# A graph network's node perceptrons: two tiles of nodes side by side, weights twice on the diagonal

### What does this kernel compute?

```python
# layer 0, after the two sums over edges
flow_total = jnp.concatenate([fwd_agg, bwd_agg], axis=1)      # [nodes, 64]
return relu(relu(flow_total @ W1n + b1n) @ W2n + b2n)         # 64 -> 64 -> 32
...
# layer 3
h = _gcn_conv(X, W1, b1, src, dst, norm, inv_deg, n_nodes)    # 32 -> 64
h = _gcn_conv(h, W2, b2, src, dst, norm, inv_deg, n_nodes)    # 64 -> 32
return relu(h)
```

### Which lines change?

A turn still takes four tiles. Two tiles now lie side by side and are transposed at once, so that the second tile's features land on the partitions under the first's. The first weights stand twice on the diagonal of a matrix of twice the size, zeros beside them, the second weights too; both are zeroed by VectorE and then loaded by two transfers each, and so is the bias. The first product has 250 columns, the second two pieces with 64 output columns each.

```diff
+            PAIRS = QUAD // 2
-                w1_s = sb(f"w1_{tag}", [k, H], c=c)
-                w2_s = sb(f"w2_{tag}", [H, D], c=c)
+                w1_s = sb(f"w1_{tag}", [2 * k, 2 * H], c=c)
+                w2_s = sb(f"w2_{tag}", [2 * H, 2 * D], c=c)
...
-                        sp.dma_start(w1_s[:, :], w1).then_inc(w_in, DMA)
-                        sp.dma_start(w2_s[:, :], w2).then_inc(w_in, DMA)
-                        sp.dma_start(b1_s[:, :], b1.rearrange("(h o) -> h o", o=1)).then_inc(w_in, DMA)
+                        sp.wait_ge(s_zero, 2)
+                        for n in range(2):
+                            at = slice(n * H, (n + 1) * H)
+                            sp.dma_start(w1_s[n * k:(n + 1) * k, at], w1).then_inc(w_in, DMA)
+                            sp.dma_start(w2_s[at, n * D:(n + 1) * D], w2).then_inc(w_in, DMA)
+                            sp.dma_start(b1_s[at, :], b1.rearrange("(h o) -> h o", o=1)).then_inc(w_in, DMA)
...
+                        nc.vector.memset(w1_s[:, :], 0.0).then_inc(s_zero, 1)
+                        nc.vector.memset(w2_s[:, :], 0.0).then_inc(s_zero, 1)
...
-                                nc.vector.tensor_copy(feat[u % 2][:, :], p_t[u % 2][:, 0:QUAD * LANES]).then_inc(s_feat, 1)
+                                nc.vector.tensor_copy(feat[u % 2][:, :], p_t[u % 2][:, 0:PAIRS * LANES]).then_inc(s_feat, 1)
...
-                                nc.scalar.activation(hid[u % 2][:, :], p_h[u % 2][:, 0:QUAD * LANES], fn, bias=b1_s[:, 0:1]).then_inc(s_act, 1)
+                                nc.scalar.activation(hid[u % 2][:, :], p_h[u % 2][:, 0:PAIRS * LANES], fn, bias=b1_s[:, 0:1]).then_inc(s_act, 1)
...
-                                for q in range(QUAD):
-                                    last = nc.tensor.transpose(p_t[u % 2][:, q * LANES:(q + 1) * LANES], cols[u % 2][:, q, :], identity[0:LANES, 0:LANES])
+                                for q in range(PAIRS):
+                                    last = nc.tensor.transpose(p_t[u % 2][:, q * LANES:(q + 1) * LANES],
+                                                               cols[u % 2][:, 2 * q:2 * q + 2, :].rearrange("p q f -> p (q f)"), identity[0:LANES, 0:LANES])
...
-                                nc.tensor.matmul(p_h[u % 2][:, 0:QUAD * LANES], w1_s[:, :], feat[u % 2][:, :], start=True, stop=True).then_inc(s_hid, 1)
+                                nc.tensor.matmul(p_h[u % 2][:, 0:PAIRS * LANES], w1_s[:, :], feat[u % 2][:, :], start=True, stop=True).then_inc(s_hid, 1)
...
-                                for q in range(QUAD):
-                                    last = nc.tensor.matmul(p_o[u % 2][:, q * D:(q + 1) * D], hid[u % 2][:, q * LANES:(q + 1) * LANES], w2_s[:, :],
+                                for q in range(PAIRS):
+                                    last = nc.tensor.matmul(p_o[u % 2][:, q * 2 * D:(q + 1) * 2 * D], hid[u % 2][:, q * LANES:(q + 1) * LANES], w2_s[:, :],
                                                             start=True, stop=True)
```

More of the change, by code:

```diff
@@ L1500, in node_mlp @@
             N = next(n for n in (5, 1) if TURNS % n == 0)
+            PAIRS = QUAD // 2
             with ExitStack() as c:
-                w1_s = sb(f"w1_{tag}", [k, H], c=c)
-                w2_s = sb(f"w2_{tag}", [H, D], c=c)
-                b1_s = sb(f"b1_{tag}", [H, 1], c=c)
+                w1_s = sb(f"w1_{tag}", [2 * k, 2 * H], c=c)
+                w2_s = sb(f"w2_{tag}", [2 * H, 2 * D], c=c)
+                b1_s = sb(f"b1_{tag}", [2 * H, 1], c=c)
                 cols = [sb(f"cols_{tag}{q}", [LANES, QUAD, k], c=c) for q in range(2)]
[L1506 to L1509, removed]
+                feat = [sb(f"feat_{tag}{q}", [2 * k, PAIRS * LANES], c=c) for q in range(2)]
+                hid = [sb(f"hid_{tag}{q}", [2 * H, PAIRS * LANES], c=c) for q in range(2)]
+                p_t = [c.enter_context(nc.psum_tensor(f"p_t_{tag}{q}", [2 * k, BANK], F32)) for q in range(2)]
+                p_h = [c.enter_context(nc.psum_tensor(f"p_h_{tag}{q}", [2 * H, BANK], F32)) for q in range(2)]
                 p_o = [c.enter_context(nc.psum_tensor(f"p_o_{tag}{q}", [LANES, BANK], F32)) for q in range(2)]
-                names = ("weights", "cols", "turned", "feat", "hidden", "activated", "product", "taken", "turn")
-                w_in, s_cols, s_tr, s_feat, s_hid, s_act, s_mm, s_out, s_turn = (sem(f"{tag}_{n}") for n in names)
+                names = ("weights", "zeroed", "cols", "turned", "feat", "hidden", "activated", "product", "taken", "turn")
+                w_in, s_zero, s_cols, s_tr, s_feat, s_hid, s_act, s_mm, s_out, s_turn = (sem(f"{tag}_{n}") for n in names)
                 def staggered(steps):
@@ L1547, in _ @@
                     def _(act):
-                        act.wait_ge(w_in, 3 * DMA)
+                        act.wait_ge(w_in, 6 * DMA)
                         with act.Fori(0, TURNS // N) as i:
@@ L1551, in _ @@
                                 act.wait_ge(s_hid, i * N + (u + 1))
-                                nc.scalar.activation(hid[u % 2][:, :], p_h[u % 2][:, 0:QUAD * LANES], fn, bias=b1_s[:, 0:1]).then_inc(s_act, 1)
+                                nc.scalar.activation(hid[u % 2][:, :], p_h[u % 2][:, 0:PAIRS * LANES], fn, bias=b1_s[:, 0:1]).then_inc(s_act, 1)
                     @block.tensor
                     def _(pe):
-                        pe.wait_ge(w_in, 3 * DMA)
+                        pe.wait_ge(w_in, 6 * DMA)
                         pe.sem_inc(s_out, 2)
```

### What does the profiler show before the change?

How to read it: one execution, slowest core, us unless ns; L and a number is a source line. 1 busy time by engine, 2 the same in 40 slices (tenths; PEclk the granted TensorE clock), 3 DMA queues, 4 the chain that set the end, 5 groups by cost and what they waited for, 6 DMA issues and landing times. The chain is left out here.

```text
span 9566.6 us, 291402 instructions
## 1 busy us (share of the span) xinstructions
PE 8299.2 (87%) x92591; PEld 6971.1 (73%) x92591; DVE 6779.3 (71%) x16661; ACT 4474.9 (47%) x10911; POOL 3252.5 (34%) x3133
## 2 busy tenths in 40 slices
PE   1999999999999999999999955777775896998797
PEld 0777777777777777777777733666665896996797
DVE  5898989999998989999899845999998001001100
ACT  0677777777777777777777731222222000000000
POOL 0666666666666666666566500000000000000000
PEclk9999999999999999999999976999998998997898
DMA  5676666676666666666667522333332886883686
GB/s 142 176 191 179 189 180 181 180 187 183 187 182 177 190 178 184 188 182 184 180 183 193 154 53 64 113 113 113 113 113 84 263 294 204 281 294 132 214 295 232
DMA packets 1216586, 1704.01 MB, mean 178 GB/s; under 512 B 397357, under 2 KB 931869, under 8 KB 1212702
## 3 DMA queue, kind: packets, MB, share of 16 engines
q1 hardware_dynamic: 959896, 1472.75, 52.0%
q10 hardware_dynamic: 155458, 135.01, 5.4%
q0 software_dynamic: 100000, 81.80, 2.9%
HBM read 1272.19 MB, written 416.81 MB: 177 GB/s over the span
## 5 line engine op out<-in xcount | busy, mean ns | idle before, releaser
L704 POOL DMA_INDIRECT records<-raw,to_row x3125 | 3251.5, 1040 | 2169.3 <-DVE to_row L751 1286.2
L1101 PE MATMUL p_flow<-w,hidden 128*128 128x64 f32 x9604 | 1344.8, 283 | 73.4 <-ACT hidden L905 17.4
L952 ACT ACTIVATE counted<-p_count 128x512 fp8e4<-128x512 f32 x2401 | 1365.7, 616 | 20.4 <-PE p_count L1119 10.6
L1101 PEld LDWEIGHTS p_flow<-w,hidden 128*128 128x128 f32 x9604 | 1176.0, 193 | 254.4 <-ACT hidden L905 165.8
L1124 PE MATMUL p_fwd<-parts 128*96 128x272 bf16 x4802 | 1336.5, 279 | 0.0
L1119 PE MATMUL p_count<-parts,from_hot 128*128 128x256 bf16 x4802 | 1311.6, 273 | 6.5 <-DVE parts L821 4.4
L1092 PE MATMUL p_hidden<-tall,w_stack 80*128 80x512 f32 (+1 forms) x2450 | 1253.1, 592 | 39.2 <-issue 39.2
L1085 PEld LDWEIGHTS p_tall<-identity,rec 128*80 128x80 f32 x4802 | 554.2, 119 | 671.6 <-issue 664.3
L1123 PE MATMUL p_bwd<-parts,from_hot 128*128 128x113 bf16 x4802 | 1030.7, 215 | 0.0
L905 ACT ACTIVATE hidden<-p_hidden,b 128x512 f32<-128x512 f32 x1225 | 831.4, 679 | 373.3 <-PE p_hidden L1092 356.0
L831 DVE TENSOR_TENSOR total<-p_bwd,total 128x388 f32<-128x388 f32 x1225 | 677.4, 553 | 309.1 <-PE p_fwd L1124 228.6
(11 more groups left out here) (224 smaller groups left out, 14887.5 us busy)
## 6 DMA issues: line engine op xcount, KB each, us to landing
dst_row<-in_dst SPq DMA_DIRECT2D x625, 320.0 KB
l_piece<-counts SPq DMA_DIRECT2D x343, 476.0 KB
l3a_piece<-counts SPq DMA_DIRECT2D x343, 476.0 KB, 4.4
l3b_piece<-counts SPq DMA_DIRECT2D x343, 476.0 KB, 4.4
counts<-counted SPq DMA_DIRECT2D x1176, 136.0 KB
l_src_row<-src_rows SPq DMA_DIRECT2D x343, 448.0 KB, 3.9
src_row<-src_rows SPq DMA_DIRECT2D x1176, 128.0 KB
rec<-records SPq DMA_DIRECT2D x49, 2550.0 KB, 10.9
```

The source lines that it names most:

```text
L704: nc.gpsimd.indirect_dma_start(out=records[z.k], out_offset=bass.IndirectOffsetOnAxis(ap=to_row[z.k][:, m, t:t + 1], axis=0), in_=raw[r][: ...
L952: nc.scalar.activation(counted[r][:, 2 * n:2 * n + 2, 0:MAIN], p_count[n][:, :].rearrange("p (b w) -> p b w", b=2), ACT.Copy, saturate=Tru ...
L1101: last = nc.tensor.matmul(p_flow[:, i * 2 * D:(i + 1) * 2 * D], hidden[q][:, i * P:(i + 1) * P], w2[:, :], start=False, stop=i == cells_in ...
```

### How fast was the old version?

| | |
|---|---|
| time, median of three runs | 9564.93 us (9561.23 to 9577.19) |
| the profiled execution | 9568.45 us, span 9566.6 us |
| TensorE matmuls busy | 8299.2 us (87%) |
| TensorE weight loads busy | 6971.1 us (73%) |
| VectorE busy | 6779.3 us (71%) |
| ScalarE busy | 4474.9 us (47%) |
| mean granted TensorE clock | 0.946 |

### What was expected?

TensorE at a 0.50 clock and its hand-overs were taken to bound both networks' 135 us stretches. Turns losing 105 us, less 4.4 us of later start, gave about 100 us less: 9465 us, range 9450 to 9482.

### What happened to the run time?

The kernel now needs 1.0% less time.

The changed kernel takes 9470.28 us (median of five runs, 9462.02 to 9474.69), the kernel before 9566.2 us (five runs, 9561.23 to 9577.19). The ratio is 0.9895, with a 95% interval of 0.9884 to 0.9906: about 96 us less.

The account below looks back on a forecast made before the run.

Parts of the forecast that it names:

- What sets the turn: Both networks' turns: TensorE and its hand-overs set the pace; feature copy and activation shrink too and stay hidden.
- the 0.88 us that four of its weight loads were priced at: Second product of a turn: four weight loads take 0.88 us, the 64-column matmuls hiding behind them; eight took 1.75.
- The size of a turn: All 50 turns of both networks: 3.36 us each instead of 5.47, 2.1 us less, 105 us in all.
- the two transposes and the first product: Start of a turn: two transposes 0.58 us, the first, wider load showing; first product with 250 columns 0.93 us.
- The rest of the turn: After the first product: 0.88 us for the second product's four loads, 0.97 us for drain, copies and hand-over.
- The later start: Ahead of each network: two memsets, about 0.4 us, and three issues at 0.6 us delay it 2.2 us, 4.4 together.
- The clock: Both networks: stays at 0.50 as TensorE gets less to do; at full speed some 50 us more would go.
- The strongest way to the other side: Turns bound by hand-overs stay near 5.4 us; later start leaves 9570 us. Chances: 0.02 within 0.2%, 0.01 slower.

Follow-up runs that it names:

- two later profiles of the same first network: Changed kernel, last network's first product padded to 128 rows, in one its transposes too; first network left as it was: 9455.32 us (transposes too) and 9454.03 us.

### Why was the prediction right, and where it was off?

**The main cause.** In both networks TensorE ran at a granted clock of 0.50 (1.2 GHz) and was busy 115 of 134 us; a turn over four tiles was its own work plus a hand-over of 0.8 us through VectorE. The change halves that work. A kernel with the halved counts on the old operand sizes (it computed only one tile of each pair), at the same clock, took the two networks from 134.3 and 133.5 us to 82.6 and 81.1 us, 104 us less; the changed kernel measured 107 us less there, and gives back 4.4 us by its later start. Fewer passes and columns account for nearly all of the gain. The median of the whole kernel went down by 96 us, from 9566.2 to 9470.28.

**What sets the turn: right.** The prediction added TensorE's phases and one hand-over, and left the feature copy and the activation aside, since they shrink too and stay hidden. Made as long as before, with TensorE's work still halved, these two gave back only 9.3 us of both networks. With the second product alone undone, a turn grew by 0.78 us, near the 0.88 us that four of its weight loads were priced at.

**The size of a turn: off both ways, and by luck the errors nearly cancelled.** 3.36 us was forecast for all 50 turns (2.1 us less, from 5.47); measured are 3.02 us in the first network (2.45 less) and 3.45 in the last (1.91 less, as that network's turn was 5.36 us before and not 5.47). The mis-sized terms are above all the two transposes and the first product, 0.58 and 0.93 us. In the first network they take 0.44 and 0.85 us: halving the first product's 1.86 us had halved a weight load in it that in fact vanishes from the path, since with operands of 128 rows the load starts while the transposes still run, 0.15 us ahead of its product. In the last network, where the first product reads 64 rows, they take 0.53 and 1.13 us: the load stays in the open and is twice as wide. The rest of the turn, the second product and the hand-over, was priced at 1.85 us and takes 1.73 in the first network and 1.80 in the last. With that product's weights and features padded to 128 rows with zeros and its columns unchanged, the last network's turn fell from 3.45 to 2.92 us.
**The later start: right.** 2.2 us a network was forecast from two memsets and three issues; 2.28 and 2.13 us were measured.

**The clock: right in number, with half of the reason.** It stayed at 0.50 in both networks, and the prediction gave as reason that TensorE gets less to do. It had not seen that the change also enlarges the operands, which alone does the opposite: with full-size operands and the old amount of work, the clock rose to 0.83 and 0.84 on the mean of the two networks, and the kernel took 9488.83 us against 9576.19. So most of this gain was to be had without halving anything, and the changed kernel sits at half clock with work that could run faster: in two later profiles of the same first network the clock rose for a few microseconds (0.55 and 0.52 on the mean), and a turn there took 2.16 us. That it stayed at 0.50 throughout in the profile of the changed kernel is in part chance. What the change does with the clock held high was not tried.

**The strongest way to the other side** was that a turn is a round of hand-overs, and stays near 5.4 us. The halved counts alone brought it to 3.43 us, with the hand-over gap unchanged at 0.79 us.

### What carries over to other kernels?

Before costing a rearrangement of small matmuls, read the granted clock of just that stretch, and price it at both levels: half the work at half the clock and the whole work at full clock came within 0.2 us a turn of one another here, and the changed kernel got only one of the two, as its clock stayed at half. Keep all operands of a chain of matmuls at 128 rows, with zeros if need be: padding one product from 64 to 128 rows took 0.5 us from a turn of 3.45, and its extra zeroing did not show in the start. When TensorE's phase is halved, look at the copy that ran beside it: at its old length it would have come to the path.

### What did the runs show of the hardware?

- At the 0.50 clock an fp32 pass of 250 columns took 0.42 us (two passes 0.85); two passes of 500 columns with the load ahead of them took 1.79 us at full operand size, and 0.91 us at 1.00.
